# Inner layer of the top-1 experts computed turned, and the opening of latent attention woven

### Which function is being tuned?

```python
# latent attention (16 heads of 4): 16 sequences of 128 tokens
c = rmsnorm(x, g1) @ w_down
q, k = rope(c @ wq), rope(c @ wk)
attn = softmax(causal(q @ k.T / sqrt(HD)))
x = x + (attn @ (c @ wv)) @ w_up            # then experts, top 2

# experts, top 1: E = 8, D = 128, F = 512
gates, idx = probs.max(-1), probs.argmax(-1)
xn = layernorm(x) * ln_g + ln_b
h = relu(xn @ W1[idx] + b1[idx])            # (t, 512)
y = (h @ W2[idx] + b2[idx]) * gates
```

### What was edited?

In latent attention the clears are split by parity and waited for where a table is first used; the casts of constants run behind the first statistics, and in the first of the two layers alone; row steps of pair 0 alternate between two PSUM units, and the front of pair 1 runs between them. In the top-1 experts ScalarE copies the expert's 128x512 W1 into one of two fixed buffers, and four products with W1 as the stationary side give the hidden tile turned; bias and Relu are shared between VectorE (pieces 0 and 1) and ScalarE (2 and 3); the copy of h, the four turns and one stage of lag go.

```diff
         def _(pool):
-            nc.gpsimd.memset(pvs[:], 1.0)
-            for parity in range(2):
+            def clear(parity):
+                nc.gpsimd.memset(vz[parity][:], 0.0)
                 nc.gpsimd.memset(ks[parity][:], 0.0)
-                nc.gpsimd.memset(qs[parity][:], 0.0)
-                last = nc.gpsimd.memset(vz[parity][:], 0.0)
-            last.then_inc(cleared.sem, 1)
...
+                nc.gpsimd.memset(qs[parity][:], 0.0).then_inc(cleared.sem, 1)
...
-            front(0, 0)
-            front(1, 1)
+            clear(0)
+            scales(0)
+            nc.gpsimd.memset(pvs[:], 1.0)
+            clear(1)
+            stacks(0, 0)
+            scales(1)
+            stacks(1, 1)
...
         def _(pe):
-            pe.wait_ge(cleared.sem, 2)
-            pe.wait_ge(wdown_ready.sem, 1)
...
-            for f in range(2):
-                if f:
-                    pe.wait_ge(*qT_ready(f - 1))
-                front_in(f)
-                front_down(f)
-                front_qkv(f)
-                front_kT(f, f)
-                front_qT(f, f)
+            front_in(0)
+            front_down(0)
+            front_qkv(0)
+            front_kT(0, 0)
+            front_qT(0, 0)
             for n in range(NP):
-                rows(0, 0, n)
-            for g in range(NG):
-                turn(0, 0, g)
+                rows(0, 0, n, (row_unit, key_unit))
+                if n == 0:
+                    front_in(1)
+                elif n == 1:
+                    front_down(1)
+                elif n == 2:
+                    front_qkv(1)
+                elif n == 3:
+                    turn(0, 0, 0)
+                elif n == 5:
+                    turn(0, 0, 1)
+                elif n == 7:
+                    turn(0, 0, 2)
+                    front_kT(1, 1)
+            front_qT(1, 1)
+            turn(0, 0, 3)
+            pe.wait_ge(cleared.sem, 4)
...
         def _(dve):
             prime(dve, max_free)
-            dve.wait_ge(*m.loads["latent attention"].done)
-            nc.vector.tensor_copy(m.ident_bf[:], m.ident)
...
-            dve.wait_ge(cleared.sem, 2)
+            if first:
+                dve.wait_ge(*m.loads["latent attention"].done)
+                nc.vector.tensor_scalar(wdown[:], m.lt_Wdown[:], m.lt_g1, None, ALU.mult).then_inc(wdown_ready.sem, 1)
...
+            front_in(0)
+            if first:
+                nc.vector.tensor_copy(m.ident_bf[:], m.ident)
...
+            front_split(front_rope(0))
+            front_stack(0, 0)
             for n in range(NP):
-                maxima(0, n)
+                maxima(0, n, (row_unit, key_unit))
                 if n % 2:
                     maxima_in(0, 0, n // 2)
+                if n == 0:
+                    front_in(1)
+                elif n == 3:
+                    roped = front_rope(1)
+                elif n == 4:
+                    front_split(roped)
+                elif n == 6:
+                    front_stack(1, 1)
...
 def experts_top1(nc, m, name):
...
-        ps_x, ps_h, ps_hT, ps_y = bank[0:2], bank[2:4], bank[4:6], bank[6:8]
+        ps_x, ps_hT, ps_y = bank[0:2], (bank[2:4], bank[4:6]), bank[6:8]
...
             def up(b):
                 expert[b] = pe.value_load(places.at[0:1, b:b + 1], min_val=0, max_val=(E - 1) * F1)
                 pe.wait_ge(*nT_ready(b))
                 if b >= 2:
-                    pe.wait_ge(*h_ready(b - 2))
-                w1 = m.e1_W1[:].rearrange("d e f -> d (e f)")
-                nc.tensor.matmul(ps_h[b % 2][:], nT[b % 2][:], w1[:, bass.ds(expert[b], F1)], start=True, stop=True)\
-                  .then_inc(up_done.sem, 1)
-
-            def hidden_turn(b):
-                pe.wait_ge(*h_ready(b))
-                if b >= 2:
                     pe.wait_ge(*hT_ready(b - 2))
+                    pe.wait_ge(*hT_high_ready(b - 2))
+                pe.wait_ge(*w1_ready(b))
                 for c in range(C):
-                    last = nc.tensor.transpose(ps_hT[b % 2][:, c * P:(c + 1) * P], h[b % 2][:, c * P:(c + 1) * P], m.ident)
-                last.then_inc(hT_done.sem, 1)
+                    last = nc.tensor.matmul(ps_hT[b % 2][c // 2][:, c % 2 * P:(c % 2 + 1) * P],
+                                            w1[b % 2][:, c * P:(c + 1) * P], nT[b % 2][:], start=True, stop=True)
+                    if c % 2:
+                        last.then_inc(up_done.sem, 1)
...
-            for b in range(NBK + 2):
+            for b in range(NBK + 1):
                 if b + 1 < NBK:
                     norm_turn(b + 1)
                 if b < NBK:
                     up(b)
-                if 0 <= b - 1 < NBK:
-                    hidden_turn(b - 1)
-                if b >= 2:
-                    down(b - 2)
+                if b >= 1:
+                    down(b - 1)
...
+            def weights(b):
+                expert = act.value_load(places.at[0:1, b:b + 1], min_val=0, max_val=(E - 1) * F1)
+                if b >= 2:
+                    act.wait_ge(*up_done(b - 2, 2))
+                nc.scalar.copy(w1[b % 2][:], m.e1_W1[:].rearrange("d e f -> d (e f)")[:, bass.ds(expert, F1)])\
+                  .then_inc(w1_ready.sem, 1)
...
             for b in range(NBK + 1):
                 if b + 1 < NBK:
                     norm(b + 1)
+                if b + 1 < NBK:
+                    weights(b + 1)
                 if b < NBK:
-                    act.wait_ge(*up_done(b))
+                    act.wait_ge(*up_done(b, 2))
                     if b >= 2:
-                        act.wait_ge(*hT_done(b - 2))
-                    nc.scalar.copy(h[b % 2][:], ps_h[b % 2][:]).then_inc(h_ready.sem, 1)
+                        act.wait_ge(*y_done(b - 2))
+                    for c in range(2, C):
+                        last = nc.scalar.activation(hT[b % 2][:, c * P:(c + 1) * P],
+                                                    ps_hT[b % 2][1][:, (c - 2) * P:(c - 1) * P], ACT.Relu,
+                                                    bias=b1[:, c, b:b + 1])
+                    last.then_inc(hT_high_ready.sem, 1)
```

More of the change, by code:

```diff
@@ L793, in _, with latent_attention @@
             finish(NB)
-def latent_attention(nc, m, name, loads=()):
+def latent_attention(nc, m, name, first, loads=()):
     TERMS_Q, TERMS_K = (0, 0, 1, 1, 0, 2), (0, 1, 0, 1, 2, 0)
@@ L811, in latent_attention @@
         steps, pool_steps = Chain(scope, "steps"), Chain(scope, "pool_steps")
-        cleared, wdown_ready = sem("cleared"), sem("wdown_ready")
+        cleared, wdown_ready, cast = sem("cleared"), sem("wdown_ready"), sem("cast")
         ms_ready, r_ready, xin_used = sem("ms_ready", 2), sem("r_ready"), sem("xin_used")
@@ L830, in latent_attention @@
         ms, r1, r = sb("ms", [P, TB]), sb("r1", [P, TB]), sb("r", [P, TB])
-        wdown = sb("wdown", [D, L])
+        wdown = m.lt_scaled_down
         xT, cT = sb("xT", [D, S]), sb("cT", [L, S])
@@ L870, in _, with scales @@
         def _(pool):
-            nc.gpsimd.memset(pvs[:], 1.0)
-            for parity in range(2):
+            def clear(parity):
+                nc.gpsimd.memset(vz[parity][:], 0.0)
                 nc.gpsimd.memset(ks[parity][:], 0.0)
-                nc.gpsimd.memset(qs[parity][:], 0.0)
-                last = nc.gpsimd.memset(vz[parity][:], 0.0)
-            last.then_inc(cleared.sem, 1)
-            pool.wait_ge(cleared.sem, 1)
-            for parity in range(2):
+                nc.gpsimd.memset(qs[parity][:], 0.0).then_inc(cleared.sem, 1)
+                pool.wait_ge(cleared.sem, 2 * parity + 1)
                 nc.gpsimd.memset(vz[parity][:, :, :, DL:DL + 1], 1.0)
[L880 to L884, removed]
+                nc.gpsimd.memset(ks[parity][:, :, :, KQ:KQ + 3], 1.0).then_inc(cleared.sem, 1)
+                pool.wait_ge(cleared.sem, 2 * parity + 2)
+            def scales(f):
                 pool.wait_ge(*ms_ready(f, 2))
@@ L889, in front, with stacks @@
                 nc.gpsimd.tensor_tensor(r[:], r1[:], m.minus_half[:, 0:TB], ALU.pow).then_inc(r_ready.sem, 1)
+            def stacks(f, parity):
                 pool.wait_ge(*split_ready(f))
@@ L900, in front @@
                 pool_steps.restart(pool)
-            front(0, 0)
-            front(1, 1)
+            clear(0)
[5 more added lines that the diff above has]
+            stacks(1, 1)
             with pool.Fori(0, NB // 2) as half:
-                front(half * 2 + 2, 0)
-                front(half * 2 + 3, 1)
+                scales(half * 2 + 2)
+                stacks(half * 2 + 2, 0)
+                scales(half * 2 + 3)
+                stacks(half * 2 + 3, 1)
         @block.tensor
@@ L921, in front_down @@
                 pe.wait_ge(*xT_ready(f))
+                if first and isinstance(f, int):
+                    pe.wait_ge(wdown_ready.sem, 1)
                 nc.tensor.matmul(ps_cT, wdown[:], xT[:], start=True, stop=True).then_inc(c_done.sem, 1)
@@ L940, in front_kT @@
                 pe.wait_ge(*qkv_ready(f))
```

(103 more changed lines are left out.)

### Where does the old version spend its time?

How to read it: one execution, slowest core, us unless ns; L and a number is a source line. 1 busy time by engine, 2 the same in 40 slices (tenths; PEclk the granted TensorE clock), 3 DMA queues, 4 the chain that set the end, 5 groups by cost and what they waited for, 6 DMA issues and landing times. The chain is left out here.

```text
span 1956.5 us, 33248 instructions
## 1 busy us (share of the span) xinstructions
PE 1382.0 (71%) x10228; PEld 917.8 (47%) x10228; DVE 1018.5 (52%) x3536; ACT 834.2 (43%) x2118; POOL 487.8 (25%) x730
## 2 busy tenths in 40 slices
PE   4999468885672899999994688857726647833583
PEld 3556324443341677777773344434413444522352
DVE  2566346666323555555553566753236854256433
ACT  2445225553222666666662265522226522233222
POOL 1111301111673000000002111116622324415353
PEclk9999659997897999999996699959967868976597
DMA  5000300000112300000000000011110001100111
GB/s 176 13 13 11 116 6 7 5 5 22 40 50 66 104 3 3 3 3 3 3 3 8 4 9 5 3 29 47 48 49 1 2 23 30 32 24 0 34 37 58
DMA packets 54643, 53.48 MB, mean 27 GB/s; under 512 B 7832, under 2 KB 46240, under 8 KB 54560
## 3 DMA queue, kind: packets, MB, share of 16 engines
q1 hardware_dynamic: 46624, 36.18, 6.0%
q0 software_dynamic: 7936, 16.27, 2.8%
HBM read 30.34 MB, written 15.93 MB: 24 GB/s over the span
## 5 line engine op out<-in xcount | busy, mean ns | idle before, releaser
L465 POOL DMA_INDIRECT rows_y<-e_yb,e_p_index x124 | 122.4, 987 | 128.0 <-ACT e_yb L2310 79.7
L459 POOL DMA_INDIRECT e_xg<-rows_x,e_p_index x124 | 122.0, 984 | 116.3 <-DVE e_p_index L425 79.8
L1115 ACT ACTIVATE lt_wts<-lt_psum_keys 128x768 f32<-128x768 f32 x128 | 104.3, 815 | 98.5 <-PE lt_psum_keys L964 98.5
L1225 DVE TENSOR_REDUCE lt_mx<-lt_psum_rows 128x2 f32<-128x256 f32 x144 | 60.8, 422 | 122.4 <-PE lt_psum_rows L964 122.4
L1394 PE MATMUL e_psum_bank<-e_W,e_tT 128*128 x156 | 93.1, 680 | 44.2 <-ACT e_tT L1446 40.5
L1681 ACT ACTIVATE at_wts<-at_masked,at_nmax 128x128 f32<-128x128 f32 (+1 forms) x256 | 113.0, 445 | 4.1 <-DVE at_nmax L1730 3.2
L2354 DVE TENSOR_SCALAR e_hT<-e_psum_bank,e_b 128x128 f32<-128x128 f32 x184 | 51.8, 344 | 120.0 <-PE e_psum_bank L2245 120.0
L1496 DVE TENSOR_TENSOR e_hid<-e_silu,e_psum_bank 128x256 f32<-128x256 f32 x78 | 32.9, 421 | 153.6 <-ACT e_silu L1456 153.6
L1725 DVE COPY at_wtsT<-at_psum_bank 128x384 f32<-128x384 f32 x128 | 71.4, 558 | 73.7 <-ACT at_sizes L1673 55.1
L1226 DVE TENSOR_REDUCE lt_mx<-lt_psum_rows 128x2 f32<-128x512 f32 x144 | 98.0, 680 | 0.0
L211 POOL TENSOR_TENSOR at_var<-at_mv,eps 128x2 f32<-128x2 f32 x8 | 1.6, 197 | 386.6 <-DVE at_mv L204 386.6
(11 more groups left out here) (439 smaller groups left out, 3837.7 us busy)
## 6 DMA issues: line engine op xcount, KB each, us to landing
e_y<-rows_y SPq DMA_DIRECT2D x24, 256.0 KB, 4.1
lt_xin<-tokens SPq DMA_DIRECT2D x20, 128.0 KB, 2.0
rows_x<-tokens SPq DMA_DIRECT2D x1, 2496.0 KB, 14.3
e_W<-in_L_ffn_w SPq DMA_DIRECT2D x2, 1024.0 KB, 7.5
rows_x<-e_tn SPq DMA_DIRECT2D x8, 256.0 KB, 2.3
e_W<-in_L_ffn_W SPq DMA_DIRECT2D x1, 2048.0 KB
rows_x<-e_xn SPq DMA_DIRECT2D x8, 256.0 KB, 2.3
e_xg<-rows_x,e_p_index POOLq DMA_INDIRECT x124, 2.5
```

What stands on the lines that cost most here:

```text
L459: self.nc.gpsimd.indirect_dma_start(self.xg[b % SLOTS][:], None, self.m.rows_x, at)\
L465: self.nc.gpsimd.indirect_dma_start(self.m.rows_y[0:self.places.K * ROWS_X, :], at, self.yb[b % STORES][:], None)\
L1115: nc.scalar.activation(wts[:, n % 4, :, :], key_unit[:, :, 0:3 * P], ACT.Exp, scale=float(DL) ** -0.5).then_inc(key_free.sem, 1)
```

### How fast was the old version?

| what | before |
|---|---|
| median of three runs | 1953.67 us (1951.65 to 1955.9) |
| profiled execution: own time, span | 1958.46 us, 1956.5 us |
| busy: PE, DVE, ACT, POOL | 71%, 52%, 43%, 25% |
| mean granted TensorE clock, whole span | 0.851 |
| first opening, 220.0 to 276.3 us | PE busy 20.62, DVE 20.73, ACT 8.48, POOL 12.88 us; clock 0.50 |
| second opening, 1046.0 to 1102.0 us | PE busy 20.87, DVE 20.65, ACT 8.72, POOL 12.88 us; clock 0.50 |
| top-1 blocks, first layer, 1623 to 1707 us | PE busy 71.31, DVE 24.76, ACT 25.03, POOL 40.06 us; clock 0.95 |
| top-1 blocks, second layer, 1847 to 1932 us | PE busy 71.48, DVE 25.90, ACT 24.88, POOL 40.18 us; clock 0.98 |
| second input tile, first opening | its load is issued at 232.29, after the weight loads; VectorE waits for it until 239.97 us |

### What was expected?

The prediction took chains of waits in the two openings and top-1 block loops as the bound: 33 us from openings plus 25 us from 46 blocks, 58 us off 1953.7, giving 1896 us, between 1876 and 1918.

### Faster or slower?

The edit saved 4.9% of the run time.

The kernel takes 1858.07 us (median of four runs, 1855.65 to 1860.95) where it took 1954.44 us beside it: 0.9509 of the time, 95% interval 0.9491 to 0.9528, or 96.4 us less.

What follows compares the result with a forecast made beforehand.

Steps and rivals of the forecast that it cites:

- both are chains rather than full engines: Two latent attention openings and block loops of two top-1 expert layers: bound by chains of waits, not by full engines.
- 0.33 + 1.06 + 1.06 + 0.48 = 2.93 us at best: Top-1 loop: new block without turns or wait, from transpose, inner product, outer product and bias, against 3.66 us before.
- The 0.2 us allowed for register loads and semaphores: Top-1 loop: 0.2 us allowed for these costs in each new block.
- 0.55 was taken: Top-1 loop: saving of 0.55 us per block over 46 blocks, 25 us.
- the wait should go: Top-1 loop: TensorE's 0.54 us wait for ScalarE's nT vanishes, because nT is ready a block earlier.
- still below: Top-1 loop: ScalarE, with weight copy, two Relus and register load added, needs some 2.2 us per block.
- The openings, put at 15 and 18 us: Latent attention: earlier front 0 and front 1 moved into the row steps gain 15 us, then 18 us; 33 us together.
- The wait for the second input: First opening: a wait counted against the gain, as that input landed near 239.9 behind the weight loads.
- VectorE's 4.3 us for front 1: Openings: VectorE's work for front 1 inside the eight row steps, 4.3 us counted against the gain.
- The way to the slower side: Top-1 loop: ScalarE's register load and copy serialize with Relus and norm, block 4.5 us, total 1960 us; slower had chance 0.04.

### Why the direction was right and the size was wrong

The main cause of the 96 us: in the two top-1 layers a block fell from 3.66 to 2.46 us, because TensorE no longer waits for ScalarE's norm, the normalized tile that the inner product needs (about 0.70 us), and no longer turns the hidden tile in four pieces (about 0.50 us). That is 1.20 us in each of 46 blocks, 55 us; with the new top-1 function alone the kernel took 1899.85 instead of 1954.65 us. The openings give the rest, 39 us by the traces; with the new openings alone the kernel took 1911.94 us, 43 us less.

- **"both are chains rather than full engines"**, said of the openings and the top-1 loops. Right for the openings, whose TensorE was busy for 20.6 of 56 us. In the top-1 loop it was half right: TensorE's issue filled about 2.9 us of the 3.66, and a chain through ScalarE held the rest.
- **The step that failed: the sum of a new block, "0.33 + 1.06 + 1.06 + 0.48 = 2.93 us at best", with 0.2 us on top.** These are the lengths of the records, and records of products that follow each other overlap. By their starts the four parts (transpose, inner product, outer product, bias) take 0.17, 0.89, 0.99 and 0.41 us, 2.46 in all. Two of these could be read from the trace before: its outer product began 0.98 us ahead of the bias, and the bias 0.42 us ahead of the next transpose. On such overlap the Trainium skill says in TensorE: Matmul & The Clock Gate, section "Step-by-step: what each phase is for", that the drain of one product overlaps the fill of the next. The trace agrees: a group of eight records that shows 1.06 us gives way to the next after 0.89 us.
- **The 0.2 us allowed for register loads and semaphores.** No row showed this term, and it cost nothing: TensorE's register load takes 0.30 us in its queue, and no idle time stands ahead of the products. Together, 0.47 us of overlap and 0.2 us of allowance over 46 blocks are 31 us, most of the 38 us by which the forecast was short. The sum as written leaves 0.53 us a block, where 0.55 was taken.
- **"the wait should go", TensorE's 0.54 us of waiting for ScalarE's norm.** The mechanism was right and was the larger half. The stretch from transpose to inner product fell from 0.87 to 0.17 us. Moving ScalarE's output copy one block later in the old loop, and nothing else, took the kernel to 1921.34 us, 33 us less. The turned product with the wait left in place saved 20 us.
- **ScalarE "still below" with its copy, Relus and register load.** Right: it was busy 42.0 of 60 us in the first layer's loop, and TensorE never waited for it there.
- **The openings, put at 15 and 18 us.** An opening makes q and k of two pairs of sequences (fronts 0 and 1) and the row maxima of the first pair in eight row steps. The mechanism was right: starting front 0 beside GpSimd's clears and weaving front 1 into the row steps gave 18.9 and 20.4. The start moved by 7.1 and 6.5 us, front 1 left the path with 13.3 us in each, and front 0 became 1.6 and 0.5 us longer, for which the forecast had no term. The allowances were too large. The wait for the second input was 0.72 us in the first opening, and not the 3 us that set the two forecasts apart, because a row step now stands ahead of it; with the clears moved and no weave it was 2.87 us. VectorE's 4.3 us for front 1 made TensorE wait 1.85 us at one row step, but the steps as a whole took 18.9 and 17.9 us, against 19.1 before. With the clears moved and front 1 left ahead of the row steps the kernel took 1944.92 instead of 1954.05 us, and the two openings gave 9.8 us; the weave with its second PSUM unit gave some 30, of which the second unit held 5.0.
- **The way to the slower side**, a block of 4.5 us because ScalarE's register load and copy stand in line with its Relus and norm, did not happen: its instructions for a block fit in 2.46 us.

### What carries over to other kernels?

Sum a TensorE-bound loop by the distances between starts in the trace, and use the length of a record only for the last product that something waits for. When a loop has an idle gap of half a microsecond, look at what stands ahead of the releasing instruction in its engine's order: here an output copy, moved by one block, was worth 33 us before any arithmetic was changed. Look whether a serial opening can be woven into the steps that follow it: here the gaps of those steps took in nearly all of front 1.

### What did the runs show of the hardware?

VectorE and GpSimd slowed each other where clears and casts now run at the same time. The timeline of the first opening after the change:

```profile
219.92 0.85 DVE L1282 CAST ident_bf<-consts 128x128 bf16<-128x128 f32 x1
220.05 0.91 DVE L1283 CAST mask_q<-consts 128x384 bf16<-128x384 f32 x1
...
220.62 1.23 POOL L874 MEMSET lt_ks<- 128x1024 bf16 x1
...
220.89 1.18 DVE L1284 CAST mask_k<-consts 128x384 bf16<-128x384 f32 x1
...
227.00 0.95 POOL L875 MEMSET lt_qs<- 128x1024 bf16 x1
227.03 1.07 DVE L1229 CAST lt_split<-lt_rope 128x256 bf16<-128x256 f32 x1
```

In the kernel before, where the casts of constants ran alone, they took 0.22 to 0.35 us, and a clear of this size took 0.95 us. The Trainium skill, in SBUF — State Buffer, section "Who interferes with whom", says that VectorE in a two-port mode and GpSimd hold one pair of ports in turn, each for a whole instruction. The trace agrees: the cast of 128x384 grew from 0.35 to 0.91 and 1.18 us, about the length of a clear.

Front 0 lost its 1.6 us in two places. The scale r, which GpSimd makes behind its clears, became the input that ScalarE waited for (2.57 us, released by GpSimd), and front 0 was 0.8 us later there than before. The cast that splits q and k, at 227.03 beside a clear, took 1.07 us instead of 0.29, which is the other 0.8 us. In the second opening, where the casts of constants are gone, the clears kept to 0.95 us, ScalarE did not wait for r, and only the splitting cast was slow (0.82 us); front 0 lost 0.5 us there.

GpSimd now has the longer period in the top-1 loop, though it does not show yet:

```profile
1607.38 0.99 POOL L465 DMA_INDIRECT rows_y<-e_yb,e_p_index  x1 [0.31 <-issue]
...
1608.67 0.97 POOL L459 DMA_INDIRECT e_xg<-rows_x,e_p_index  x1 [0.30 <-PE e_psum_bank L2265]
...
1609.94 0.99 POOL L465 DMA_INDIRECT rows_y<-e_yb,e_p_index  x1 [0.30 <-issue]
```

A scatter and a gather come every 2.56 us, against 2.46 us of TensorE. In the first layer TensorE waited for a gather once, 0.9 us at the start. After that, six tiles gathered ahead of the loop cover what GpSimd loses, 0.10 us per block, which is an estimate of 2.3 us over 23 blocks.
